# Grouped attention on one Trainium2 core: maximum first, values one unit later, projections spread anew

### What does this kernel compute?

```python
q = (h @ wq).reshape(B, S, 32, 64)
k = (h @ wk).reshape(B, S, 8, 64)
v = (h @ wv).reshape(B, S, 8, 64)
q, k = _rope(q, k)
k, v = repeat(k, 4, axis=2), repeat(v, 4, axis=2)
scores = einsum('bqhd,bkhd->bhqk', q, k) / sqrt(64)
attn = softmax(where(causal, scores, -1e30))
x = x + einsum('bhqk,bkhd->bqhd', attn, v).reshape(B, S, 2048) @ wo
```

### Which lines change?

VectorE's part of an iteration begins with `score_max(i)`; the copy of the turned probabilities, the output's lower half and the reciprocal follow. TensorE begins with the scores; values of unit i - 4 come ahead of the turn of unit i - 3, the projection behind it, and the output projection is of unit i - 5. The loop has one iteration more. `spare`, which VectorE clears ahead of the maximum, gets two columns in turn. The residual addition moves from the fifth to the sixth iteration of the next sequence. Of the projections 6 instead of 8 stand ahead of the loop; query group 2 of a sequence is projected in the sequence's own units 0 and 1, and the others move: 3 to units 2 and 4, 4 to units 5 and 6, keys of the next sequence to 8 and 9, its query group 1 to 10 and 12, its values to 13 and 14.

```diff
--- before.py
+++ after.py
@@ -73,10 +73,10 @@
 
 def in_place_order():
 
-    first = [(KEY, 0), (KEY, 1), (1, 0), (1, 1), (VAL, 0), (VAL, 1), (2, 0), (2, 1)]
+    first = [(KEY, 0), (KEY, 1), (1, 0), (1, 1), (VAL, 0), (VAL, 1)]
     order = [(0, c, t, -1) for c, t in first]
-    own = [(3, 0), (3, 1), (4, 0), (4, 1)]
-    following = [(KEY, 0), (KEY, 1), (VAL, 0), (VAL, 1), (1, 0), (1, 1), (2, 0), (2, 1)]
+    own = [(2, 0), (2, 1), (3, 0), (3, 1), (4, 0), (4, 1)]
+    following = [(KEY, 0), (KEY, 1), (1, 0), (1, 1), (VAL, 0), (VAL, 1)]
     at = [0, 1, 2, 4, 5, 6, 8, 9, 10, 12, 13, 14]
     for b in range(B):
         groups = [(b, c, t) for c, t in own] + [(b + 1, c, t) for c, t in following if b + 1 < B]
@@ -85,7 +85,8 @@
 
 
 SIDE = in_place_order()
-SIDE_BANK = [(7, 6, 5, 2, 1, 0, 7, 6)[n] if n < 8 else 7 for n in range(len(SIDE))]
+FIRST_SIDES = 6
+SIDE_BANK = [(7, 6, 5, 2, 1, 0)[n] if n < FIRST_SIDES else 7 for n in range(len(SIDE))]
 ROPES = [n for n, g in enumerate(SIDE) if g[1] != VAL]
 VALS = [n for n, g in enumerate(SIDE) if g[1] == VAL]
 QS = [n for n, g in enumerate(SIDE) if g[1] not in (KEY, VAL)]
@@ -96,8 +97,8 @@
 
     order = [(0, 0, -1, 4, "act"), (0, 1, -1, 3, "vec"), (1, 0, -1, 4, "act"), (1, 1, -1, 3, "vec"),
              (2, 0, -1, 4, "act"), (3, 0, -1, 3, "vec")]
-    at = {(3, 0): 2, (3, 1): 3, (4, 0): 5, (4, 1): 7, (1, 0): 13, (1, 1): 14, (2, 0): 15, (2, 1): 17}
-    keys = {(0, 0): 8, (0, 1): 9, (1, 0): 10, (1, 1): 11}
+    at = {(2, 0): 2, (2, 1): 3, (3, 0): 4, (3, 1): 6, (4, 0): 7, (4, 1): 8, (1, 0): 12, (1, 1): 14}
+    keys = {(0, 0): 9, (0, 1): 10, (1, 0): 10, (1, 1): 11}
     later = []
     for n, (b, c, t, _) in enumerate(SIDE):
         if n < 4 or c == VAL:
@@ -105,7 +106,7 @@
         if c == KEY:
             later += [(n, h, (b - 1) * AU + keys[t, h]) for h in range(2)]
         else:
-            later.append((n, 0, t if n < 8 else (b - 1 if c < 3 else b) * AU + at[c, t]))
+            later.append((n, 0, (b - 1 if c == 1 else b) * AU + at[c, t]))
     later.sort(key=lambda r: r[2])
     return order + [(n, h, u, None, "dma") for n, h, u in later]
 
@@ -164,7 +165,7 @@
         wg_hi = sb("wg_hi", [P, KB, NE], F16)
         wg_lo = sb("wg_lo", [P, KB, NE], F16)
         route = sb("route", [P, 384], F32)
-        spare = sb("spare", [P, 1], F32)
+        spare = sb("spare", [P, 2], F32)
         tiny = sb("tiny", [P, 4 * GH * 4], F32)
         fp8_scale = sb("fp8_scale", [P, T, KB, 2], F32)
         inv0_t = sb("inv0", [P, TC], F32)
@@ -1063,13 +1064,11 @@
                     nc.scalar.activation(p, p, ACT.Exp, bias=anm[:, u % 4, h:h + 1], scale=-1.0,
                                          accum_out=asum[:, u % 4, h:h + 1]).then_inc(a_exp, 1)
 
-            for n in sides_at(-1)[:6]:
+            for n in sides_at(-1):
                 token_hi(n)
             for r in turns_at(-1):
                 if TURNS[r][4] == "act":
                     turned_tokens(r)
-            for n in sides_at(-1)[6:]:
-                token_hi(n)
             for i in range(UNITS + 4):
                 if i >= 4:
                     output_hi(i - 4)
@@ -1509,7 +1508,7 @@
                 vec.wait_ge(a_scores, u + 1)
                 if u >= 4:
                     vec.wait_ge(a_pt_trans, u - 3)
-                nc.vector.memset(spare[:, :], 0.0)
+                nc.vector.memset(spare[:, u % 2:u % 2 + 1], 0.0)
                 for h in range(GH):
                     last = nc.vector.tensor_tensor_reduce(ap_[u % 4][:, h, 0:L], head_scores(u, h), causal[:, S - L:S],
                                                           1.0, 3.4e38, ALU.add, ALU.min, anm[:, u % 4, h:h + 1])
@@ -1546,16 +1545,16 @@
             for r in turns_at(-1):
                 if TURNS[r][4] == "vec":
                     turned_tokens(r)
-            for i in range(UNITS + 4):
+            for i in range(UNITS + 5):
+                if i < UNITS:
+                    score_max(i)
                 if 3 <= i < UNITS + 3:
                     pt_first(i - 3)
+                if 4 <= i < UNITS + 4:
+                    output_lo(i - 4)
                 if 1 <= i <= UNITS:
                     row_reciprocal(i - 1)
-                if i >= 4:
-                    output_lo(i - 4)
-                if i < UNITS:
-                    score_max(i)
-                if i > AU and i % AU == 4:
+                if i > AU and i % AU == 5 and i < UNITS:
                     add_attention(i // AU - 1)
                 for n in sides_at(i):
                     if n in ROPES:
@@ -2045,17 +2044,17 @@
             pe.wait_ge(kb_zeroed, TB)
             for r in turns_at(-1):
                 turn_tokens(r)
-            for i in range(UNITS + 4):
+            for i in range(UNITS + 5):
+                if i < UNITS:
+                    a_score(i)
+                if 4 <= i < UNITS + 4:
+                    a_values(i - 4)
                 if 3 <= i < UNITS + 3:
                     a_turn(i - 3)
-                if i < UNITS:
-                    a_score(i)
                 for n in sides_at(i):
                     project(n)
-                if 3 <= i < UNITS + 3:
-                    a_values(i - 3)
-                if i >= 4:
-                    out_projection(i - 4)
+                if i >= 5:
+                    out_projection(i - 5)
             pe.wait_ge(x4_added, T)
             keep_busy(22)
             transpose_tokens(4, work)
```

### Where does the old version spend its time?

How to read it: one execution, slowest core, us unless ns; L and a number is a source line. 1 busy time by engine, 2 the same in 40 slices (tenths; PEclk the granted TensorE clock), 3 DMA queues, 4 the chain that set the end, 5 groups by cost and what they waited for, 6 DMA issues and landing times.

```text
span 827.0 us, 16334 instructions
## 1 busy us (share of the span) xinstructions
PE 622.4 (75%) x5400; PEld 423.1 (51%) x5400; DVE 570.0 (69%) x1932; ACT 436.9 (53%) x1213; POOL 461.6 (56%) x422
## 2 busy tenths in 40 slices
PE   0367997578888557789999998997768877777760
PEld 0133665356656444466666766766643444444540
DVE  5999558788888779677786886785558433444445
ACT  4833442177877513575766676666621455555540
POOL 1041753188897713686986995774321565655630
PEclk9758998779999968899999999999997899999995
DMA  9400131224744600240423223224036222222327
GB/s 296 177 1 1 52 102 47 81 77 154 229 152 128 217 1 0 52 78 14 91 55 87 40 50 55 52 40 166 1 139 260 63 90 73 87 81 82 88 61 254
DMA packets 83467, 78.05 MB, mean 94 GB/s; under 512 B 49408, under 2 KB 75776, under 8 KB 82880
## 3 DMA queue, kind: packets, MB, share of 16 engines
q1 hardware_dynamic: 78880, 64.39, 26.8%
q0 software_dynamic: 4512, 12.71, 5.2%
HBM read 47.53 MB, written 18.55 MB: 80 GB/s over the span
## 4 chain that ended last, share of the span: by engine, by line
PE 33%; DVE 27%; ACT 12%; issue 11%; POOL 9%; another core or an unknown queue 3%; DMA 2%; SPq 1%; DVEq 0%; ACTq 0%; POOLq 0%
PE ps L1826 5%; ACT arena L1063 5%; PE ps L2118 5%; PE ps L2024 4%; PE ps L2040 3%; DVE arena L1514 3%; PE ps L2141 2%; PE ps L1883 2%; PE ps L2007 2%; ACT arena L979 2%; POOL arena L837 2%; POOL arena L831 1%; PE ps L2130 1%; PE ps L1750 1%
## 5 line engine op out<-in xcount | busy, mean ns | idle before, releaser
L1063 ACT ACTIVATE arena<-arena,tiny 128x128 f32<-128x128 f32 (+1 forms) x256 | 113.2, 443 | 45.8 <-DVE tiny L1514 45.7
L837 POOL TENSOR_TENSOR arena<-arena,tiny 128x512 f32<-128x512 f32 x64 | 93.8, 1466 | 56.5 <-DVE tiny L1526 56.4
L1522 DVE COPY arena<-ps 128x512 f32<-128x512 f32 x64 | 44.2, 690 | 57.1 <-PE ps L2007 56.8
L2024 PE MATMUL ps<-arena 128*64 128x128 f32 x768 | 56.1, 279 | 27.1 <-ACT arena L1049 15.2
L1514 DVE CUSTOM_DVE_ANT_0 arena<-ps,causal 128x128 f32<-128x128 f32 (+1 forms) x256 | 75.9, 352 | 0.5 <-issue 0.5
L878 POOL DMA_INDIRECT y_store<-arena x47 | 46.4, 988 | 53.4 <-DVE arena L1685 47.3
L2118 PE MATMUL ps<-arena 128*128 (+1 forms) x282 | 68.6, 379 | 7.6 <-issue 7.5
L1826 PE MATMUL ps<-arena,xt_hi 128*128 128x512 f16 (+1 forms) x224 | 64.2, 372 | 7.9 <-DVE xt_lo L1286 3.7
L2024 PEld LDWEIGHTS ps<-arena 128*64 128x64 f32 x768 | 41.8, 136 | 49.5 <-issue 36.0
L872 POOL DMA_INDIRECT arena<-h_store,arena x47 | 46.0, 980 | 33.9 <-DVE arena L1645 19.9
L1659 DVE SCALAR_TENSOR_TENSOR ps<-ps,arena 128x256 f32<-128x256 f32 x47 | 20.3, 432 | 61.8 <-ACT arena L1115 44.6
(11 more groups left out here) (295 smaller groups left out, 1709.7 us busy)
## 6 DMA issues: line engine op xcount, KB each, us to landing
e_store<-arena SPq DMA_DIRECT2D x13, 768.0 KB, 4.3
arena<-e_store SPq DMA_DIRECT2D x13, 768.0 KB, 9.8
work<-w_dram SPq DMA_DIRECT2D x27, 256.0 KB, 4.6
xn<-w_dram SPq DMA_DIRECT2D x21, 256.0 KB, 4.7
arena<-w_gate_up_t_dram SPq DMA_DIRECT2D x2, 1024.0 KB, 9.0
arena<-wq_dram SPq DMA_DIRECT2D x2, 1024.0 KB, 8.2
arena<-wo_dram SPq DMA_DIRECT2D x2, 1024.0 KB, 5.6
work<-y_store SPq DMA_DIRECT2D x8, 256.0 KB, 5.6
```

The source lines that it names most:

```text
L837: nc.gpsimd.tensor_tensor(p, p, arec[:, u % 4, :].unsqueeze(2).broadcast_to([P, GH, L]), ALU.mult)\
L1063: nc.scalar.activation(p, p, ACT.Exp, bias=anm[:, u % 4, h:h + 1], scale=-1.0, accum_out=asum[:, u % 4, h:h + 1]).then_inc(a_exp, 1)
L2024: last = mm(ps[half * HD:(half + 1) * HD, 5, pair * P:(pair + 1) * P], av[b % 2][:, k, g * HD:(g + 1) * HD], apt[:, u % 2, k, h * P:(h + 1 ...
```

### How long did it take before?

| what | value |
|---|---|
| runs, median of 3 | 793.95 us (793.32 to 794.41) |
| the profiled execution's own time, as the span of its rows | 827.0 us |
| TensorE busy | 622.4 us, 75% |
| VectorE busy | 570.0 us, 69% |
| GpSimd busy | 461.6 us, 56% |
| ScalarE busy | 436.9 us, 53% |

### What was predicted before the run?

A loop of waits through ScalarE, TensorE and VectorE was taken to bind the attention loop, TensorE's issue afterwards. Terms -1.8 - 3.1 - 3.3 - 3.8 - 8.6 - 1.3 = -21.9; 793.95 - 21.5 gave 772.5 us, range 764 to 782.

### What happened to the run time?

The kernel now needs 0.83% less time.

The changed kernel takes **787.13 us** (median of 4 runs, 786.28 to 789.19) against 793.63 for the kernel before, measured beside it: ratio 0.9917, 95% interval 0.9895 to 0.9938. It is faster, as forecast, but by 6.5 us where 21.5 were forecast, and outside the range of 764 to 782.

A forecast was written before the change was run, and what follows sets the result against it.

The forecast's parts named there:

- sequences 0, 1 and 2: Units 0 to 47 of the loop: 62.0, 63.0 and 63.0 us forecast, gains of -3.1, -3.3 and -3.8.
- units 48 to 62: Last sequence, with six projections instead of four: 51.7 us forecast for 60.30, a gain of -8.6.
- the end: After the last scores: the addition into x starts ahead of GpSimd's normalising and takes some 1.8 instead of 3.15 us, -1.3.
- the start: Ahead of the loop, four whole rotations instead of six: first scores at 334.7 instead of 336.5 us, -1.8.
- The old loop: Exponentials, ScalarE's copy, values, output projection, turn, VectorE's copy, maximum: 7.78 us per two units without projections, 2.20 of it waits.
- rival 1: GpSimd, in order and waiting for VectorE's later reciprocal, leads sequences 0 to 2 and eats the gain there: 781 us, chance 0.12.
- Rival 2: Query group 2's four-unit lead before its scores is too short by 2.5 us in each of four sequences: 782.5, chance 0.07.
- rivals 2 and 3: The third: same place, lateness not made up in every sequence, so slower; 804 us at 8 us per sequence, chance 0.03.
- the pair at 5.7: Two units without projections would take about 5.7 us instead of 7.78, TensorE bound: 5.58 of issue plus 0.15.
- issue count of 5.58: TensorE's issue for two units without projections, read from a stretch without waits: even unit 2.58, odd 3.00 us.
- the other loop's 5.28: New tie between iterations, turn, VectorE's copy, subtraction, values, next turn: 5.28 us per two units, less than issue.
- The floor of a sequence: TensorE's issue for a sequence with twelve projections: 8 x 5.58 + 12 x 1.39 = 61.3 us.

The follow-up runs named there:

- e5_banks: e3_val with the values of odd units in PSUM bank 4 instead of 5, no instruction moved: 776.77 us.
- e3_val: The changed kernel with the first half of the next sequence's values projected at unit 12, ahead of its query group's second half at 13: 779.58 us.
- e6_cut: e3_val with GpSimd's nine pieces of the expert-weight cut moved to units behind which no sum is due in the next unit: 776.34 us.
- e8_places: e6_cut with the same count of pieces per sequence, but those of sequences 0 to 2 at units with a sum due behind them: 781.32 us.
- c4_add: e3_val, e5_banks and e6_cut together, last pieces at units 56, 57, 59, residual addition ahead of the maximum at units 21, 37, 53: 769.86 us.
- e2_spread: The old orders on TensorE and VectorE with the new tables of projections and turns, six groups ahead of the loop: 796.97 us.
- e1_order: The changed kernel's orders on TensorE and VectorE with the old tables, eight groups ahead of the loop: 783.03 us.
- e4_lag5: The changed kernel with values and output projection one unit later still, and VectorE's subtraction ahead of its copy: 798.40 us.

### Why was the prediction wrong?

The shortfall by stage, measured less forecast: sequences 0, 1 and 2 +5.1, +5.8 and +2.7, units 48 to 62 +1.9, the end +0.7, the start -1.7. Together 14.5 us, next to the 14.6 from 772.5 to 787.1.

**What held.** The old loop is gone: the pair went from 7.78 to 6.03 us, values hardly wait for ScalarE's copy, units 48 to 62 lost 6.7 of the 8.6 forecast. The addition into x came out as argued from the order of issue, and the normalising waited for it. VectorE, then GpSimd, in the changed kernel:

```profile
594.77 1.73 DVE L1563 TENSOR_TENSOR x<-x,xn 128x1536 f32<-128x1536 f32 x1
```

```profile
594.93 3.32 POOL L838 TENSOR_TENSOR arena<-arena,tiny 128x1024 f32<-128x1024 f32 x1 [1.84 <-DVE tiny L1525]
```

In the earlier trace rows it was 3.15 and 1.89. Here the addition issues 0.16 ahead of the normalising, there 0.35 behind it. This agrees with the rule of the Trainium skill, page "SBUF — State Buffer", section "Who interferes with whom", by which issue order decides who blocks. The end as a whole gained 0.6, not 1.3: the remaining iterations go in a lockstep of TensorE and the subtraction, 0.55 us of wait in each of four; e5_banks, which loosens it, took 14.45.

**The step that failed: the terms for sequences 0, 1 and 2.** Those of sequences 1 and 2 allowed 1.2 us each "for places where GpSimd's cutting of expert weights makes a halving late", that of sequence 0 took off a gain from unit 8 on, and none held a wait of a projection. I had the pieces: the earlier trace rows show a projection waiting for ScalarE's copy (L1826 for L1023, 1.7), and I wrote that GpSimd "can lead only locally". What I did not do is follow the moved groups through every queue. The new table puts the values' groups behind both halves of the next sequence's first query group; thereby the copy out of bank 7 comes behind a halving, the halving behind a sum, the sum behind a piece of the cut. e3_val, which mends the copy's place, gives back 9.6 us between scores(0) and (63), e6_cut 4.5 more: with these two, sequences 0 to 2 take 187.6 us, and the 13.6 that they missed by are accounted for. They do not meet the forecast one by one (58.8 for 62.0, then 64.4 for 63.0 twice): the term for sequence 0 was too cautious, and the sum agrees in part by luck. Of rival 1 the engine and the stage were right, the mechanism was not: GpSimd is not short of time (55.7 of 68.8 us busy in sequence 1), and e6_cut and e8_places show that the same work hurts or not by its place. Rival 2 came in one of its four sequences: the scores of unit 4, in sequence 0, waited 2.0 us for a transposing DMA. The places named for rivals 2 and 3, units 20, 36 and 52, show no such wait.

**The step that was mis-sized: the pair at 5.7.** I took the issue count of 5.58 from a stretch of the old order, where scores are followed by a projection and turns by scores, and the other loop's 5.28 as a sum over the pair, and took the larger. Both were too simple. In the new order the same groups issue in 5.86, since the time to the next start depends on what follows: in e5_banks scores of an even unit take 0.54 up to the values, in the old stretch 0.45 up to the projection; of an odd unit 0.97 for 0.87; turns of an odd and of an even unit, with the output projection behind them, 0.93 and 0.49 for 0.87 and 0.44. And the loop and the issue bind different halves: from an even turn over copy and subtraction to the next values the changed kernel takes 1.86 (578.12 to 579.98), where issue in e5_banks takes 1.69 and my sum had 1.61, which the other half's slack does not repay. The floor of a sequence, 61.3 by the same count, was too low as well: c4_add's 62.92 is bound by TensorE, and the earlier trace rows had TensorE busy for 62.59 and 62.68 us in sequences 1 and 2 already.

**The gain ahead of the loop,** -1.8, is not shown: scores(0) came at 333.0, but in the other kernels with the new tables, whose work ahead of the loop is the same, at 332.9 (e8_places) to 338.9 (e2_spread), and in e1_order, with the old ones, at 334.1.

The time that I forecast for sequences 0 to 2 can be had, but not by this change: 188.0 us were forecast, and c4_add takes 184.2, with four edits on top of it.

### What carries over to other kernels?

When a table moves work between units, write down for each moved group every queue that it now passes, what stands ahead of it there, and what that waits for; a shared bank or buffer joins queues that look separate. Put long optional pieces of an in-order engine where nothing that another engine waits for is due behind them: here moving nine pieces and nothing else (e7_cut_only) gained 7.4 us, the change itself 6.5. A count of issue holds for the order in which it was read, and where halves of a period have different bounds, take the larger in each half, not over the whole.

### What did the runs show of the hardware?

The clock made the long wait dearer. Windows of the changed kernel around unit 14; the granted clock is the third column from the right:

```profile
384.00:388.50 4.50, 4.50 (x40) 3.23 (x40) 3.10 (x20) 0.37 (x2) 4.50 (x3) 1.00 0.17 36
388.50:392.70 4.20, 0.04 (x1) 0.00 (x0) 1.20 (x3) 3.82 (x13) 2.73 (x4) 0.74 0.14 28
392.70:397.30 4.60, 4.54 (x16) 2.33 (x17) 0.00 (x0) 1.55 (x9) 1.56 (x1) 0.50 0.68 202
397.30:400.00 2.70, 2.70 (x32) 2.21 (x31) 1.84 (x10) 0.96 (x3) 0.00 (x0) 1.00 0.00 0
```

TensorE stood idle from 388.5 to 392.7, the granted clock fell within that, and the 4.6 us of work behind it ran at 0.50, which is 1.2 GHz; at 2.4 GHz they are 2.3. So the wait of 4.23 us cost some 6.5. e3_val bears this out: it leaves 0.4 of each of the three waits, and took 6.05 us off sequence 0 (3.8 of wait and the 2.3), but 2.7 and 0.75 off sequences 1 and 2, next to the waits alone (2.7 and 0.8). The wait of 3.10 at unit 30 was followed by matmuls at full pace (two of 128x512 in 0.60, where the two at unit 14 took 1.03), while in e4_lag5 a wait of 2.94, at 434 us, was followed by 0.50: the length of the wait alone does not tell. The row at unit 30, then the window of e4_lag5:

```profile
463.80 0.60 PE L1825 MATMUL ps<-arena,xt_hi 128*128 128x512 f16 x2 [3.10 <-ACT arena L1024]
```

```profile
434.05:437.00 2.95, 2.91 (x14) 1.96 (x14) 1.94 (x5) 0.76 (x4) 2.95 (x3) 0.50 0.03 6
```
